# Graph attention with a residual norm on eight cores: head 0 is attended among the late projections, the bias is added to the residual, and parts of x's preparation change engines

## The chip, the cores and the metric

One Trainium2 chip, one program on all 8 cores. Each core computes 768 of the 6144 rows of the output and reads everything it needs for that itself; the cores do not exchange data. The metric is device microseconds of the slowest core. A comparison counts as faster or slower here only beyond 2%.

PE is TensorE, PEld its weight loads, DVE VectorE, ACT ScalarE, POOL GpSimd, SP the engine that issues all transfers.

## What is computed

```python
h = (x @ W.T + b).reshape(N, H, DH).transpose(1, 0, 2)      # N 6144, H 8, DH 64
a = jnp.einsum('hnd,hdk->hnk', h, aw)
scores = leaky_relu(a[:, :, 0][:, :, None] + a[:, :, 1][:, None, :], 0.2)
p = softmax(where(adj > 0, scores, NEG)); p = where(adj > 0, p, 0)
out = einsum('hij,hjd->hid', p, h)                          # back to (N, 512)
return layernorm(x + out)
```

The softmax rows sum to one, so the bias of h passes through the attention unchanged.

## The kernel before

**The units of work.** The 6144 nodes j are 48 tiles of 128. A core holds its own 768 rows i as six blocks of 128. Exponentials are factored: for a head and a tile, the attention weights of 128 j by 768 i are `max(s_i, r_j) * mask`, one tile of "words", each a 32 bit word whose halves are a bf16 leading part and an f16 rest. TensorE multiplies the words of a tile with that tile's values (64 columns and a denominator, each as lead and rest, 130 columns) and adds up over the 48 tiles in PSUM: 12 matmuls per tile and head (lines 340 and 342), 48 tiles, 8 heads.

**Stage 1, scores (to about 75 us).** x arrives by SP in 48 loads of 256 KB into `XS` = 8 slots. ACT writes the f16 lead of each tile (`lead_x`, line 404), POOL the f16 rest, x minus lead (`rest_x`, line 703), DVE the largest |x| (`top_x`, line 483). A slot is loaded again when the rest and the maximum are done. TensorE scores each tile (`score_tile`, lines 269 and 271) and projects 15 "early" tiles among them (`project_tile`, line 284: twelve matmuls of 512 columns): four ahead of the scores, one after each tile of `PROJECTS_AT`. DVE takes each projection out of PSUM, scales it by 1/W_SCALE and adds the bias (`take_h`, line 494). Before the first score, TensorE makes the score weights (`make_score_weights`, lines 255 and 258), which need w_n, aw and b_col from DRAM; b_col is issued last of the three.

**Stage 2, late projections (about 80 to 168 us).** Maxima over everything give scale factors (lines 572 to 600), then `pack` turns s and r into words (lines 501 to 509). TensorE projects the other 33 tiles, over four PSUM banks. For each, DVE runs `take_h`, and for two tiles at a time, in the order of the tiles, `scale_values` (line 515, from SBUF into a ring `y` of `YS` = 4); ACT writes their f16 lead (`lead_values`, line 408), POOL their rest (`rest_values`, line 708). ACT also makes the 48 masks from adjacency tiles of 384 KB (`make_mask`, line 366), which SP loads into 4 slots after all of x. Of head 0, only the first words are made in this stage.

**Stage 3, heads 0 to 7 (168 to about 403 us).** For each head and tile, either DVE makes the word tile in one instruction (`make_word`, line 524), or ACT does in two (`excess`, line 376, and `lift`, line 382) and POOL applies the mask (`mask_word`, line 698). `POOL_TILES` gives POOL 17, 16, 17, 16, 17, 16, 17 and 18 of a head's 48 tiles. ACT lifts a tile only after it has issued the excess of its next one ("held"). Words lie in a ring of `RING` = 15 slots, freed tile by tile by TensorE (`tiles_done`). The order of each engine's stream is written out by hand. At tile 12 of head h+1 ACT takes head h's sums out of PSUM (`take_sums`, line 416), at 15 and 29 POOL adds and divides them (`add_parts`, lines 717 and 721; `add_head`, lines 726 and 730), into the residual `res`. Head 7 ends with a norm of `res` and the stores.

Of the kernel before, what the change touches and what calls it, by code (L numbers as in the profile page):

```python
# [8 lines left out]
F_OUT = HEADS * DH  # L9
# [22 lines left out]
PROJECTED_EARLY = FIRST + len(PROJECTS_AT)  # L32
CONVERTS = 2
YS = 4
S_WORDS_AT = 24
AHEAD = 5
WORDS_AHEAD = 7
EDGE = 9
GROUP = 12
GROUPS = TILES // GROUP  # L40
# [7 lines left out]
PS_H = 4  # L48
# [8 lines left out]
TINY = 1e-30  # L57
LAST = (HEADS - 1) * DH
# [7 lines left out]
def masks_by(i):  # L66

    return -(-(i + 1) * TILES // (TILES - AHEAD))

# [6 lines left out]
def attend_block(nc, ctx, t):  # L76
# [27 lines left out]
    bias_max, part_max, all_max = sb("bias_max", [P, 1]), sb("part_max", [P, STATS]), sb("all_max", [P, STATS])  # L104
# [7 lines left out]
    with ExitStack() as front:  # L112
        def fsb(name, shape, d=f32):
            return front.enter_context(nc.sbuf_tensor(name, shape, d))
        x_in = fsb("x_in", [P, XS, KB, P])
        score = fsb("score", [P, TILES, SC])
        r_arg, r_expo, r_lead = (fsb(n, [P, TILES * HEADS]) for n in ("r_arg", "r_expo", "r_lead"))
        fsb("between", [P, (RING - RAW) * ROWS - XS * KB * P - TILES * SC - 3 * TILES * HEADS])
        raw = fsb("raw", [P, RAW, ROWS], i32)
    word = sb("word", [P, RING, ROWS])  # L120
    with ExitStack() as front:
        w_parts = front.enter_context(nc.sbuf_tensor("w_parts", [P, 2, KB, F_OUT], f16))
        bias_row = front.enter_context(nc.sbuf_tensor("bias_row", [P, F_OUT], f32))
    res = sb("res", [P, RT, F_OUT])

# [20 lines left out]
    ps_h = [acc[k // BANKS][:, k % BANKS, :] for k in range(PS_H)]  # L146
# [16 lines left out]
    x_led, x_split = sem("x_led"), sem("x_split")  # L163
# [16 lines left out]
    res_loaded = sem("res_loaded")  # L180
# [10 lines left out]
    with nc.Block() as block:  # L191

        @block.sync
        def _(sp):
            def load_x(i):

                if i >= XS:
                    sp.wait_ge(x_split, i - XS + 1)
                    sp.wait_ge(x_maxed, i - XS + 1)
                sp.dma_start(x_in[:, i % XS, :, :], t["x_t"][i]).then_inc(x_loaded[i % XS], 16)  # L200

            def load_raw(i):
                if i >= RAW:
                    sp.wait_ge(masks_made, i - RAW + 1)
                sp.dma_start(raw[:, i % RAW, :], adj_tiles[i]).then_inc(raw_loaded[i % RAW], 16)
# [6 lines left out]
            sp.dma_start(w_n, t["w_n"].rearrange("(b f) k -> f b k", f=P)).then_inc(wn_loaded, 16)  # L212
            sp.dma_start(aw_sb[:, :, :], t["aw"].rearrange("(b f) s -> f b s", f=P)).then_inc(small_loaded, 16)
            sp.dma_start(b_col[:, :], t["b_col"]).then_inc(small_loaded, 16)
            for i in range(FIRST, XS):
                load_x(i)
            sp.dma_start(bias_row[:, :], t["b"].broadcast_to([P, F_OUT])).then_inc(bias_loaded, 16)
# [18 lines left out]

            sp.wait_ge(projected, TILES)
            sp.wait_ge(h_out, TILES)
# [9 lines left out]
        def _(pe):  # L248
# [12 lines left out]

            def score_tile(i):
                pe.wait_ge(x_split, i + 1)
# [11 lines left out]
            def project_tile(i):  # L275
                pe.wait_ge(x_split, i + 1)
                if i >= PS_H:
                    pe.wait_ge(h_out, i - PS_H + 1)
                x = x_parts(i)
                for kb in range(KB):  # L280
                    if i == 0:
                        pe.wait_ge(w_split, kb + 1)
                    for x_part, w_part in ((0, 0), (0, 1), (1, 0)):
                        last = nc.tensor.matmul(ps_h[i % PS_H], x[:, x_part, kb, :], w_parts[:, w_part, kb, :],  # L284
# [21 lines left out]
            pe.wait_ge(ident_set, 1)  # L306
            for i in range(PROJECTED_EARLY, TILES):
                project_tile(i)
                if i == PROJECTED_EARLY:
                    pe.wait_ge(stats_set, 3)  # L310
                    nc.tensor.transpose(ps_top, part_max[:, :], ident[:, :]).then_inc(stats_turned, 1)
                    pe.wait_ge(tops_set, 1)
                    nc.tensor.transpose(ps_all, top[:, 0:1].broadcast_to([STATS, P]), ident[0:STATS, 0:STATS]
                                        ).then_inc(tops_spread, 1)
                if i == PROJECTED_EARLY + 4:
                    pe.wait_ge(words_packed, 1)
                    spread_words()

            def wait_word(h, k):
                if k in POOL_TILES[h]:  # L320
                    pe.wait_ge(pool_words, words_before(POOL_TILES, h, k) + 1)
                else:
                    pe.wait_ge(dve_words, words_before(DVE_TILES, h, k) + 1)

            for h in range(HEADS):
                own = acc[h % 2]

                if h < 2:
                    pe.wait_ge(h_out, TILES - PS_H + BANKS * (h + 1))
                else:  # L330
                    pe.wait_ge(sums_out, h - 1)

                def multiply(k, b):

                    hi, lo = halves((h * TILES + k) % RING)
                    v = values(k)[:, h, :]
                    for place in range(PER_BANK):
                        i = b * PER_BANK + place
                        out = own[:, b, place * PAIR:(place + 1) * PAIR]
                        nc.tensor.matmul(out, hi[:, i * P:(i + 1) * P], v, start=k == 0 and place == 0, stop=False,  # L340
                                         skip_group_check=True)
                        last = nc.tensor.matmul(out[:, COL:PAIR], lo[:, i * P:(i + 1) * P], v[:, 0:COL], start=False,  # L342
                                                stop=True, skip_group_check=True)
                    return last

                edge = EDGE if h == HEADS - 1 else 0
                for k in range(TILES - edge):
                    if h == 0:
                        pe.wait_ge(rests_split, k + 1)
                        pe.wait_ge(dens_split, k // GROUP + 1)  # L350
                    wait_word(h, k)
                    for b in range(BANKS):
                        last = multiply(k, b)
                    last.then_inc(tiles_done, 1)
                for b in range(BANKS if edge else 0):
                    for k in range(TILES - edge, TILES):
                        if b == 0:
                            wait_word(h, k)
                        last = multiply(k, b)
# [3 lines left out]
        def _(act):  # L363
            def make_mask(i):
                act.wait_ge(raw_loaded[i % RAW], slot_count(i, RAW))
                nc.scalar.activation(mask[:, i, :], raw[:, i % RAW, :], ACT.Sigmoid,  # L366
                                     bias=step[:, 0:1], scale=2 * HALF_STEP, saturate=False).then_inc(masks_made, 1)

            def excess(h, k):

                n = h * TILES + k
                if n >= RING:
                    act.wait_ge(tiles_done, n - RING + 1)
                if h == 0:
                    act.wait_ge(masks_made, k + 1 if k < RING - RAW else TILES)
                nc.scalar.activation(word[:, n % RING, :], s_sb[:, h % 2, :], ACT.Relu, bias=neg_r_word[:, k, h:h + 1]  # L376
                                     ).then_inc(excess_set, 1)

            def lift(h, k):
                out = word[:, (h * TILES + k) % RING, :]  # L380
                act.wait_ge(excess_set, words_before(POOL_TILES, h, k) + 1)
                nc.scalar.activation(out, out, ACT.Identity, bias=r_word[:, k, h:h + 1]).then_inc(maxed, 1)  # L382
# [23 lines left out]
            def lead_values(i):  # L406
                act.wait_ge(scaled, i + 1)
                nc.scalar.activation(values(i)[:, :, 0:DH], y[:, i % YS, :, :], ACT.Copy).then_inc(leads_split, 1)  # L408
                if i % GROUP == GROUP - 1:

                    own = slice(i - GROUP + 1, i + 1)
                    act.wait_ge(den_set, 1)
                    nc.scalar.activation(every_value[:, own, :, DH], den_g[:, own, :], ACT.Copy).then_inc(dens_led, 1)
# [9 lines left out]
            act.wait_ge(step_set, 1)  # L423
            masks = 0
            for i in range(1, TILES):
                lead_x(i)
            act.wait_ge(args_set, 1)
# [4 lines left out]
            for i in range(TILES):  # L432
                while masks < min(TILES, masks_by(i)):
                    make_mask(masks)
                    masks += 1
                if i == S_WORDS_AT:
                    take_words()
                if i == TILES - AHEAD:

                    act.wait_ge(words_packed, 3)  # L440
                    act.wait_ge(x_split, TILES)
                    act.wait_ge(s_placed, 1)
                if i >= TILES - AHEAD:
                    excess(0, POOL_TILES[0][i - TILES + AHEAD])
                lead_values(i)
                if i >= TILES - AHEAD:
                    lift(0, POOL_TILES[0][i - TILES + AHEAD])
            for h in range(HEADS):
                act.wait_ge(s_placed, h + 1)
                held = None  # L450
                for k in range(TILES):
                    if h + 1 < HEADS and k == PLACE_AT:
                        place_words(h + 1)
                    if k in POOL_TILES[h][0 if h else AHEAD:]:
# [4 lines left out]
                    if h and k == TAKE_AT:  # L459
# [20 lines left out]
        def _(dve):  # L480
            def top_x(i):
                dve.wait_ge(x_loaded[i % XS], slot_count(i, XS))
                nc.vector.tensor_reduce(x_max[:, i:i + 1], x_in[:, i % XS, :, :], AX.XY, ALU.max, apply_absolute_value=True  # L483
# [308 lines left out]
```

## Time and profile before

| | us |
|---|---|
| median of 3 runs | 420.94 |
| lowest, highest | 420.44, 433.8 |
| the profiled execution | 417.69 |
| span of its slowest core, core 0 | 415.6 |
| spans of the eight cores | 408.8 to 415.6 |

The trace is of the profiled execution. All rows are of core 0, unless a row names another. Times in a row count from the start of the span. The 2.1 us between the span and the execution's time lie around the first and last instruction.

Of core 0's span, the engines are busy: PE 87%, DVE 90%, ACT 82%, POOL 84%. Groups of instructions name tiles as out<-in, with partitions x elements. "x250" is a count.

### The profile page before, as it was taken

Reading aid. Unit: us, or ns where it says so; the run is one execution under the profiler, and the core shown is the slowest. Engines: PE = TensorE matmul, PEld = TensorE weight load, DVE = VectorE, ACT = ScalarE, POOL = GpSimd, SP = SyncE. Lnnn points to the kernel's source line nnn. Section 1 sums busy time; section 2 is a strip of 40 time slices with the busy share of each in tenths; the row PEclk is TensorE's granted clock in tenths of the full one; section 3 lists DMA queues with packets and bytes.
Section 4 is the critical chain, followed back from the end, with each engine's and each line's share of the span. In section 5 each row is a group of like instructions: output and inputs, shape, how many; then the busy total and the mean of one; then the engine's idle time right before and its main releaser. Section 6 shows DMA issues by size and latency. Waiting matters only on the chain.

```text
span 415.6 us, 12976 instructions; the slowest of 8 cores (408.8 to 415.6 us)
## 1 busy us (share of the span) xinstructions
PE 362.5 (87%) x5617; PEld 279.0 (67%) x5617; DVE 372.0 (90%) x519; ACT 342.8 (82%) x450; POOL 349.3 (84%) x272
## 2 busy tenths in 40 slices
PE   2898999899999899998889989889989889798790
PEld 0364555344433344798879889889989889797780
DVE  2439997599998979999999999999999999999965
ACT  4171754178999987899999999999999999999953
POOL 1387999246989877989899999998999999999971
PEclk9968999899999999999999999989999999999987
DMA  8955988066888960401001001010000010000004
GB/s 195 260 181 146 272 249 270 31 186 185 273 282 257 286 204 38 153 5 39 3 3 39 3 4 40 3 38 6 3 39 4 3 39 3 2 4 2 3 2 151
DMA packets 18520, 40.60 MB, mean 98 GB/s; under 512 B 2544, under 2 KB 2592, under 8 KB 18464
## 3 DMA queue, kind: packets, MB, share of 16 engines
q1 hardware_dynamic: 18464, 39.78, 31.8%
q8 instruction: 44, 0.72, 0.7%
q14 instruction: 12, 0.10, 0.1%
HBM read 38.18 MB, written 1.60 MB: 96 GB/s over the span
## 4 chain that ended last, share of the span: by engine, by line
DVE 33%; POOL 23%; ACT 15%; PE 10%; DMA 9%; issue 6%; SPq 1%; POOLq 0%; DVEq 0%; ACTq 0%
DVE word L524 26%; POOL word L698 13%; POOL place L703 8%; PE acc L284 7%; ACT word L376 6%; DMA raw<-adj_t_dram 4%; ACT word L382 4%; DMA b_col<-b_col_dram 3%; DVE y L515 3%; ACT mask L366 3%; DVE place L494 2%; DMA x_in<-x_t_dram 1%; ACT place L408 1%; PE s_ps L255 1%; PE acc L340 1%
## 5 line engine op out<-in xcount | busy, mean ns | idle before, releaser
L340 PE MATMUL acc<-place,word 128*128 128x130 f16 x2304 | 210.1, 222 | 26.5 <-POOL word L698 26.4
L524 DVE SCALAR_TENSOR_TENSOR word<-s_ps,r_word,mask 128x768 f32<-128x768 f32 x250 | 232.6, 1008 | 0.0
L340 PEld LDWEIGHTS acc<-place,word 128*128 128x128 bf16 x2304 | 203.0, 98 | 32.8 <-POOL word L698 28.8
L698 POOL TENSOR_TENSOR word<-word,mask 128x768 f32<-128x768 f32 x134 | 207.9, 1582 | 6.7 <-ACT word L382 4.1
L342 PE MATMUL acc<-place,word 128*128 128x65 f16 x2304 | 208.6, 194 | 0.0
L342 PEld LDWEIGHTS acc<-place,word 128*128 128x128 f16 x2304 | 202.9, 99 | 0.1
L284 PE MATMUL acc<-w_parts,place 128*128 128x512 f16 x576 | 136.7, 397 | 11.6 <-DVE w_parts L530 8.3
L376 ACT ACTIVATE word<-s_sb,neg_r_word 128x768 f32<-128x768 f32 x134 | 122.9, 922 | 0.9 <-PE acc L342 0.9
L382 ACT ACTIVATE word<-word,r_word 128x768 f32<-128x768 f32 x134 | 123.0, 923 | 0.0
L284 PEld LDWEIGHTS acc<-w_parts,place 128*128 128x128 f16 x576 | 56.7, 101 | 83.9 <-issue 16.5
L708 POOL TENSOR_TENSOR place<-y,place 128x512 f16<-128x512 f32 x48 | 62.4, 1312 | 26.6 <-ACT place L408 26.3
L703 POOL TENSOR_TENSOR place<-x_in,place 128x512 f16<-128x512 f32 x48 | 53.9, 1158 | 19.5 <-ACT place L404 19.5
L404 ACT ACTIVATE place<-x_in 128x512 f16<-128x512 f32 x48 | 30.0, 630 | 33.7 <-DMA x_in<-x_t_dram 32.9
L515 DVE TENSOR_TENSOR y<-place,scaled_g 128x512 f32<-128x512 f32 x48 | 51.6, 1100 | 3.1 <-POOL place L708 2.5
L366 ACT ACTIVATE mask<-raw,step 128x768 fp8e4<-128x768 int32 x48 | 44.6, 935 | 3.5 <-DMA raw<-adj_t_dram 3.3
L483 DVE TENSOR_REDUCE x_max<-x_in 128x1 f32<-128x512 f32 x48 | 32.2, 676 | 5.8 <-DMA x_in<-x_t_dram 5.8
L494 DVE SCALAR_TENSOR_TENSOR place<-acc,bias_row 128x512 f32<-128x512 f32 x48 | 32.7, 682 | 5.1 <-PE acc L284 5.0
L408 ACT ACTIVATE place<-y 128x512 f16<-128x512 f32 x48 | 29.7, 618 | 8.7 <-DVE y L515 8.4
L269 PE MATMUL s_ps<-wa_parts,place 128*128 128x32 f16 x192 | 11.9, 177 | 3.7 <-DVE score L488 1.9
L269 PEld LDWEIGHTS s_ps<-wa_parts,place 128*128 128x128 f16 x192 | 11.1, 96 | 5.6 <-POOL place L703 3.7
L488 DVE TENSOR_REDUCE score<-s_ps 128x16 f32<-128x32 f32 x48 | 8.3, 181 | 6.1 <-PE s_ps L271 6.1
L271 PE MATMUL s_ps<-wa_parts,place 128*128 128x16 f16 x192 | 11.7, 169 | 0.0
(85 smaller groups left out, 107.1 us busy)
## 6 DMA issues: line engine op xcount, KB each, us to landing
raw<-adj_t_dram SPq DMA_DIRECT2D x48, 384.0 KB, 4.6
x_in<-x_t_dram SPq DMA_DIRECT2D x48, 256.0 KB, 4.7
s_sb<-s_rows_dram SPq DMA_DIRECT2D x7, 384.0 KB, 3.5
res<-x_dram SPq DMA_DIRECT2D x1, 1536.0 KB, 7.2
out_dram<-res SPq DMA_DIRECT2D x6, 256.0 KB, 2.3
place<-w_t_dram SPq DMA_DIRECT2D x4, 256.0 KB, 6.6
place<-w_n_dram SPq DMA_DIRECT2D x1, 1024.0 KB, 11.3
bias_row<-b_dram SPq DMA_DIRECT2D x1, 256.0 KB, 13.8
```

The costliest lines, as they stand in the source:

```text
L284: last = nc.tensor.matmul(ps_h[i % PS_H], x[:, x_part, kb, :], w_parts[:, w_part, kb, :], start=kb == 0 and x_part + w_part == 0, stop=kb ...
L340: nc.tensor.matmul(out, hi[:, i * P:(i + 1) * P], v, start=k == 0 and place == 0, stop=False, skip_group_check=True)
L342: last = nc.tensor.matmul(out[:, COL:PAIR], lo[:, i * P:(i + 1) * P], v[:, 0:COL], start=False, stop=True, skip_group_check=True)
L366: nc.scalar.activation(mask[:, i, :], raw[:, i % RAW, :], ACT.Sigmoid, bias=step[:, 0:1], scale=2 * HALF_STEP, saturate=False).then_inc(ma ...
L376: nc.scalar.activation(word[:, n % RING, :], s_sb[:, h % 2, :], ACT.Relu, bias=neg_r_word[:, k, h:h + 1]).then_inc(excess_set, 1)
L382: nc.scalar.activation(out, out, ACT.Identity, bias=r_word[:, k, h:h + 1]).then_inc(maxed, 1)
L494: nc.vector.scalar_tensor_tensor(out=projections(i), in0=ps_h[i % PS_H].rearrange("p (h d) -> p h d", h=HEADS), scalar=1.0 / W_SCALE, in1= ...
L515: nc.vector.tensor_tensor(y[:, i % YS, :, :], projections(i), scaled_g[:, i, :].unsqueeze(2).broadcast_to([P, HEADS, DH]), ALU.mult).then_ ...
L524: nc.vector.scalar_tensor_tensor(out=word[:, n % RING, :], in0=s_ps[h % 2][:, 0:ROWS], scalar=r_word[:, k, h:h + 1], in1=mask[:, k, :], op ...
L698: nc.gpsimd.tensor_tensor(tile, tile, mask[:, k, :], ALU.mult).then_inc(pool_words, 1)
L703: nc.gpsimd.tensor_tensor(x[:, 1, :, :], x_in[:, i % XS, :, :], x[:, 0, :, :], ALU.subtract).then_inc(x_split, 1)
L708: nc.gpsimd.tensor_tensor(own[:, :, COL:COL + DH], y[:, i % YS, :, :], own[:, :, 0:DH], ALU.subtract).then_inc(rests_split, 1)
```

## The change

**Head 0 among the late projections.** Stage 2 is now `LATE` = 33 steps j, each projecting tile 15 + j. In the order `VALUES_AT`, late tiles 15 to 18 come first, then early and late tiles in turn, then 34 to 47. Step j scales, leads and rests one tile (j < 4), two (4 to 18), one (19 to 32). From step 8, TensorE also attends head 0 after each projection: two tiles a step to step 18, then 23 tiles over 14 steps, 45 in all. The words of head 0 keep seven tiles ahead of that. The late projections use two PSUM banks from tile 19 on (`BANK_OF`), because the other two collect head 0, and a bank is free when its tile has been scaled. In head 0 POOL has 12 tiles (`TWELVE`, the first is 17), DVE 36. Masks and adjacency loads follow `VALUES_AT`, two masks a step, three before the exponentials. The words of head 0 use 11 slots up to word 36.

**Late tiles are scaled from PSUM.** `take_h` is gone for them; 1/W_SCALE goes into `scaled_g`. For the 15 early tiles ACT copies the projection (`take_h` on ACT, without bias).

**The bias joins the residual.** POOL adds `bias_row` to `res` in six instructions of 128x512 f32, at tiles 2, 6, 10, 14, 18 and 22 of head 2. `bias_max` and its reduction are gone.

**x's rest parts.** Every fourth `rest_x` is DVE's. `top_x` now reads the f16 leads of two tiles at once (24 instructions in place of 48), and an x slot waits for the rest alone.

**Start.** aw and b_col are issued before w_n. Denominators are split in 15 small groups in place of 4.

```diff
-POOL_TILES = (SEVENTEEN, SIXTEEN, SEVENTEEN, SIXTEEN, SEVENTEEN, SIXTEEN, SEVENTEEN, EIGHTEEN)
+TWELVE = (17, 20, 23, 26, 29, 31, 34, 36, 39, 41, 44, 46)
+POOL_TILES = (TWELVE, SIXTEEN, SEVENTEEN, SIXTEEN, SEVENTEEN, SIXTEEN, SEVENTEEN, EIGHTEEN)
+VALUES_AT = tuple(range(EARLY, EARLY + LEADING)) + tuple(
+    k for i in range(EARLY) for k in (i, EARLY + LEADING + i)) + tuple(range(2 * EARLY + LEADING, TILES))
+BANK_OF = tuple(k % PS_H if k < EARLY + LEADING else PS_H // 2 + k % 2 for k in range(TILES))
+ATTENDS_FROM, ATTENDS_FAST, ATTENDS_UNTIL = 8, 19, 45
...
 SP
-                if i >= XS:
-                    sp.wait_ge(x_split, i - XS + 1)
-                    sp.wait_ge(x_maxed, i - XS + 1)
+                if i >= XS and (i - XS) % DVE_REST_EVERY == DVE_REST_EVERY - 1:
+                    sp.wait_ge(x_split_dve, dve_rests(i - XS + 1))
+                elif i >= XS:
+                    sp.wait_ge(x_split, pool_rests(i - XS + 1))
...
 TensorE
+            for j in range(LATE):
+                project_tile(EARLY + j)
+                if j == 0:
+                    find_tops()
+                if j == SPREAD_AT:
+                    pe.wait_ge(words_packed, 1)
+                    spread_words()
+                if j == ATTENDS_FROM:
+                    pe.wait_ge(scaled, LEADING)
+                for m in range(attended, attended_by(j)):
+                    attend(0, m)
+                attended = attended_by(j)
+            for m in range(attended, TILES):
+                attend(0, m)
...
 ScalarE
+                if taken < EARLY and i >= (TAKES_FIRST + taken if taken < FIRST else PROJECTS_AT[taken - FIRST] + TAKES_AFTER):
+                    take_h(taken)
+                    taken += 1
...
+            for j in range(LATE):
+                for m in values_of_step(j):
+                    lead_values(m)
+                if j == S_WORDS_AT:
+                    take_words()
+                for i in range(masks, masks_by(j)):
+                    make_mask(i)
...
+                for m in range(seen, words_by(j)):
+                    if m in POOL_TILES[0]:
+                        excess(0, m)
+                        if held is not None:
+                            lift(0, held)
+                        held = m
...
 VectorE
+            def scale_values(m):
+                i = VALUES_AT[m]
+                if i < EARLY:
+                    dve.wait_ge(h_out, i + 1)
+                    own = projections(i)
+                else:
+                    dve.wait_ge(projected, i + 1)
+                    own = ps_h[i].rearrange("p (h d) -> p h d", h=HEADS)
+                if m >= YS:
+                    dve.wait_ge(rests_split, m - YS + 1)
...
 GpSimd
+            def add_bias(k):
+                pool.wait_ge(res_loaded, 16)
+                pool.wait_ge(bias_loaded, 16)
+                pool.wait_ge(heads_added, 1)
+                nc.gpsimd.tensor_tensor(res[:, k, :], res[:, k, :], bias_row[:, :], ALU.add).then_inc(biased, 1)
```

## Rows read from the trace of the kernel before

**Rows 1.** Busy us, share of the span and instructions, by engine
```profile
PE 362.5 (87%) x5617; PEld 279.0 (67%) x5617; DVE 372.0 (90%) x519; ACT 342.8 (82%) x450; POOL 349.3 (84%) x272
```
**Rows 2.** Busy time by stretch: PE, PEld, DVE, ACT, POOL, then clock, DMA share, GB/s
```profile
42.00:65.00 23.00, 23.00 (x278) 13.06 (x277) 21.65 (x56) 14.66 (x24) 22.48 (x21) 1.00 0.88 252
65.00:75.40 10.40, 8.63 (x131) 5.32 (x130) 6.32 (x21) 3.15 (x5) 9.93 (x9) 1.00 0.80 253
80.27:168.25 87.98, 84.69 (x392) 37.85 (x392) 81.64 (x105) 75.89 (x110) 66.71 (x52) 1.00 0.66 202
168.25:197.90 29.65, 26.83 (x586) 26.02 (x585) 29.62 (x33) 28.57 (x36) 27.81 (x19) 1.00 0.22 70
198.00:230.00 32.00, 28.12 (x636) 27.47 (x633) 32.00 (x37) 32.00 (x41) 30.64 (x23) 1.00 0.05 15
```
**Rows 3.** Who waited for whom from 200 to 405 us
```profile
PE acc L340 <- POOL word L698: 23.6, 34, 1.7
POOL word L698 <- ACT word L382: 3.0, 6, 1.1
```
**Rows 4.** Timeline of the scoring stage: start, length, engine and line, idle before
```profile
20.65 3.75 PE L255 MATMUL s_ps<-aw_sb,place 128*128 128x16 f32 x32 [1.51 <-DMA b_col<-b_col_dram]
31.49 0.19 DVE L488 TENSOR_REDUCE score<-s_ps 128x16 f32<-128x32 f32 x1 [4.32 <-PE s_ps L271]
34.62 4.39 PE L284 MATMUL acc<-w_parts,place 128*128 128x512 f16 x12
69.58 2.75 PE L284 MATMUL acc<-w_parts,place 128*128 128x512 f16 x12
75.39 0.19 DVE L488 TENSOR_REDUCE score<-s_ps 128x16 f32<-128x32 f32 x1 [0.92 <-PE s_ps L271]
75.20 4.44 PE L284 MATMUL acc<-w_parts,place 128*128 128x512 f16 x12
```
**Rows 5.** Chain that ended last: a merged piece of POOL
```profile
42.52 32.42 POOL place L703 x29
```
**Rows 6.** Timeline of DVE: start of stage 2, packing the words
```profile
86.28 1.05 DVE L501 TENSOR_SCALAR s_arg<-s_expo 128x48 f32<-128x48 f32 x1
90.63 0.96 DVE L501 TENSOR_SCALAR r_arg<-r_expo 128x384 f32<-128x384 f32 x1
94.53 1.29 DVE L515 TENSOR_TENSOR y<-place,scaled_g 128x512 f32<-128x512 f32 x2
```
**Rows 7.** Durations in ns, min/median/max, by line; L698 from 161 to 174 us
```profile
L515 DVE TENSOR_TENSOR y<-place,scaled_g x48: 675/1006/1628, 84.3 to 170.1; 128x512 f32<-128x512 f32 x48
L494 DVE SCALAR_TENSOR_TENSOR place<-acc,bias_row x48: 673/679/693, 31.6 to 169.4; 128x512 f32<-128x512 f32 x48
L708 POOL TENSOR_TENSOR place<-y,place x48: 1112/1197/1629, 86.2 to 173.0; 128x512 f16<-128x512 f32 x48
L698 POOL TENSOR_TENSOR word<-word,mask x4: 2005/2014/2023, 161.8 to 171.0; 128x768 f32<-128x768 f32 x4
L408 ACT ACTIVATE place<-y x48: 607/614/632, 85.5 to 171.6; 128x512 f16<-128x512 f32 x48
L366 ACT ACTIVATE mask<-raw,step x48: 918/922/1080, 83.8 to 155.8; 128x768 fp8e4<-128x768 int32 x48
```
**Rows 8.** Timeline from head 0 to head 7: DVE, ACT and POOL
```profile
171.51 39.86 DVE L524 SCALAR_TENSOR_TENSOR word<-s_ps,r_word,mask 128x768 f32<-128x768 f32 x43
197.21 0.92 ACT L382 ACTIVATE word<-word,r_word 128x768 f32<-128x768 f32 x1
199.69 0.80 ACT L416 ACTIVATE sums<-acc 128x780 f32<-128x780 f32 x1
202.21 3.22 POOL L698 TENSOR_TENSOR word<-word,mask 128x768 f32<-128x768 f32 x2 [0.79 <-ACT word L382]
215.31 0.94 POOL L730 TENSOR_TENSOR res<-res,sums 128x384 f32<-128x384 f32 x1
393.11 9.13 POOL L698 TENSOR_TENSOR word<-word,mask 128x768 f32<-128x768 f32 x6
```

More of the change, by code:

```diff
@@ L57 @@
 TINY = 1e-30
+ROUNDED_UP = 1.0 + 2.0 ** -9
 LAST = (HEADS - 1) * DH
@@ L275, in project_tile @@
             def project_tile(i):
-                pe.wait_ge(x_split, i + 1)
-                if i >= PS_H:
-                    pe.wait_ge(h_out, i - PS_H + 1)
+                wait_x(i)
+                holder = max((k for k in range(i) if BANK_OF[k] == BANK_OF[i]), default=None)
+                if holder is not None and holder < EARLY:
+                    pe.wait_ge(h_out, holder + 1)
+                elif holder is not None:
+                    pe.wait_ge(scaled, PLACE_OF[holder] + 1)
                 x = x_parts(i)
@@ L325, in _ @@
[L325 to L329, printed above, removed]
+                if j == ATTENDS_FROM:
[5 more added lines that the diff above has]
+                attend(0, m)
+            for h in range(1, HEADS):
+                if h == 1:
+                    pe.wait_ge(scaled, TILES)
@@ L330, in _ @@
                 else:
                     pe.wait_ge(sums_out, h - 1)
[L333 to L344, printed above, removed]
@@ L346, in _ @@
-                edge = EDGE if h == HEADS - 1 else 0
[L347 to L354, printed above, removed]
+                edge = EDGE if h == HEADS - 1 else 0
+                for m in range(TILES - edge):
+                    attend(h, m)
@@ L355, in _ @@
                 for b in range(BANKS if edge else 0):
-                    for k in range(TILES - edge, TILES):
+                    for m in range(TILES - edge, TILES):
                         if b == 0:
-                            wait_word(h, k)
-                        last = multiply(k, b)
+                            wait_word(h, m)
+                        last = multiply(h, m, b)
                     last.then_inc(banks_done, 1)
@@ L404, in lead_x, with take_h, lead_values @@
                 nc.scalar.activation(x_parts(i)[:, 0, :, :], x_in[:, i % XS, :, :], ACT.Copy).then_inc(x_led, 1)
[L406 to L413, printed above, removed]
+            def take_h(i):
+                act.wait_ge(projected, i + 1)
+                if i < FIRST:
+                    act.wait_ge(scored, i + 1)
+                act.wait_ge(x_maxed, i // 2 + 1)
+                nc.scalar.activation(projections(i), ps_h[i].rearrange("p (h d) -> p h d", h=HEADS), ACT.Copy).then_inc(h_out, 1)
+            def lead_values(m):
+                act.wait_ge(scaled, m + 1)
+                nc.scalar.activation(values(VALUES_AT[m])[:, :, 0:DH], y[:, m % YS, :, :], ACT.Copy).then_inc(leads_split, 1)
+                for after, first, end in DEN_GROUPS:
+                    if after == m:
+                        act.wait_ge(den_set, 1)
+                        nc.scalar.activation(every_value[:, first:end, :, DH], den_g[:, first:end, :], ACT.Copy).then_inc(dens_led, 1)
             def take_sums(h, b=slice(0, BANKS)):
@@ L631, in _ @@
[L631 to L638 removed]
+                if j == ATTENDS_FROM - 1:
+                    dve.wait_ge(words_packed, 3)
+                    dve.wait_ge(x_split, pool_rests(TILES))
+                    dve.wait_ge(s_placed, 1)
```

377 lines of the change are left out of this document (220 added, 157 removed).

## The prediction

> **What bounds the kernel now.** I read the page's busy shares first, then the busy time by stretch, the waits, and single timelines. No engine is busy over 90% of the span [rows 1], so the bound changes from stage to stage.
>
> In the scoring stage TensorE has no gap from 42 to 65 us, but from 65 to 75.4 it is busy for only 8.63 of 10.40 us while POOL is nearly full [rows 2]. POOL's 29 rests run without a gap from 42.5 to 74.9 us, 32.42 / 29 = 1.12 us each [rows 5]. So both are near the limit, and POOL sets the last score at 75.4 [rows 4]. From 80.3 to 168.2, stage 2, TensorE is busy for 84.7 of 88.0 us and DVE for 81.6. In head 0 DVE is full, and from 198 us on DVE and ACT are full and POOL has 30.6 of 32 us [rows 2]. TensorE waits 23.6 us for POOL's words there, and POOL only 3.0 us for ACT [rows 3]. The three makers of words are the bound together, and TensorE has about 10% left.
>
> **The scoring stage.** POOL now has 36 rests and DVE 12. Four tiles cost POOL 3 x 1.12 = 3.4 us. The shortest `scale_values` takes 0.675 us and the longest 1.628, and POOL's words beside them take 2.01 us [rows 7], against 9.13 / 6 = 1.52 later [rows 8]: with two inputs in SBUF the two engines hold each other up. If DVE's rest (0.65, as the shortest scaling) does the same, four tiles cost POOL 4.0 us, 1.0 a tile. TensorE already needs, from the projection at 34.62 to the end of the one at 69.58 (+ 2.75), 37.7 us for eleven projections and 35 scores, 1.08 a tile; 1.8 us of it are there because the first took 4.39 us [rows 4] instead of 12 x 84.69 / 392 = 2.6 [rows 2]. So TensorE is the bound.
>
> Where does it start? The score weights waited for b_col to 20.65, 1.51 us after TensorE was free [rows 4]. With b_col first, w_n is last; I take half, 0.8 us, of 0 to 1.5. Between the first score (31.0, read out at 31.49) and the projection at 34.62 lie 3.6 us [rows 4], in which TensorE waits for DVE, whose `take_h` (0.68 each) stands among the scores; ACT does it now, and I count 1.5. So the projection starts at 30.2 + 1.5 = 31.7 and the eleventh ends at 69.4. The last scores, with ACT's last copy, lead and rest of tile 47, add 1.3 to 2.5 us, and a first projection at full clock would give back up to 1.8: last score at 70.7. Then projection 15 runs beside the maxima. It took 4.44 us after TensorE had idled [rows 4]; at 2.6 it ends with the maxima, so from the last score to the second late projection I count 3.3 us instead of the 4.9 from 75.4 to 80.3. That is at **74.0, 6.3 us earlier** (bounds 3 and 8). The longer wait of loads for `top_x` goes too, at no price, as TensorE covers it.
>
> **Stage 2 and head 0.** It took 80.3 to 197.9, 117.6 us. A projection is 2.6 us; a tile of head 0 is 12 of the 586 matmuls in 26.83 us [rows 2], 0.55 us.
> - Steps 1 to 9 hang on DVE: scale factors until 2.6 us, four scalings, the first pack (86.28 to 88.8, 2.5 us), the second (90.63 to 94.53, 3.9 us) [rows 6], and scalings of two tiles a step, at 0.68 from PSUM (`take_h`, which reads PSUM, never leaves 0.673 to 0.693) and about 1.1 from SBUF [rows 7]; then seven words at 39.86 / 43 = 0.93 [rows 8]. Projection 25 needs step 8 scaled, which stands behind the seven words: it starts 29.5 us in. TensorE alone would be there at 26.
> - Steps 10 to 18: 9 x (2.6 + 1.1) = 33.3 us. DVE has 0.68 + 1.1 + 1.86 = 3.6 us a step, level with TensorE. From step 12 on ACT has about 4.1 us (two leads, two masks, two thirds of an excess and a lift for each of two tiles) and POOL 4.1 (two rests at 1.12, two thirds of a word, the small denominators, and DVE's turns on SBUF). Seven steps at 0.4 over TensorE: 3 us, bounds 0 and 6.
> - Steps 19 to 32: 14 x 2.6 + 23 x 0.55 = 49 us, the others being below that. The three last tiles: 1.6.
>
> Sum 29.5 + 33.3 + 3 + 49 + 1.6 = 116 us, so head 0 ends at **190.0** instead of 197.9. What disappears, 33 `take_h` of 0.68 us, was DVE's, and TensorE becomes the bound at once; hence only 1.6 us. The early `take_h`, 15 copies on ACT, lie in its idle time of the scoring stage (busy 14.7 of 23 us [rows 2]); without that cover they are 9 us.
>
> **Heads 1 to 7.** By 190 the words of head 1 are made up to where ACT must take head 0's sums. It takes them at once, at 190.2, before at 199.69: 9.5 us gained. POOL's next word starts 2.5 us later, as before (202.21) [rows 8], so at 192.7. From there to the end of its last word, 393.11 + 9.13 = 402.2, POOL needed 200.0 us. Six bias additions come on top. None is in the trace; by elements (512) they lie between `res<-res,sums` (384, 0.94 us, of which 0.04 overlap) and a word (768, 1.52) [rows 8], so 1.11 us each, 6.7 us (bounds 5.4 and 9.1). POOL, now behind ACT, stops waiting for it: 2.2 of the 3.0 us [rows 3] come back. Its last word ends at 192.7 + 200.0 + 6.7 - 2.2 = 397.2. Behind it wait TensorE, and through the ring DVE and ACT, which by themselves would be 9.5 us early. The tail from 402.2 to 415.6 is unchanged.
>
> Total: 415.6 - 9.5 + 6.7 - 2.2 = **410.6 us** of span, 5.0 less. The profiled execution's 417.69 is 3.3 below the median of 420.94; on the median's footing the forecast is **415.9 us**.
>
> **A rule against the change.** The trace shows a scaling stretched from 0.675 to 1.628 us beside POOL [rows 7]. The Trainium skill (SBUF — State Buffer, section "SBUF: two separate sides") says that a DVE operation with two SBUF inputs and a GpSimd operation that reads SBUF exclude each other for the whole instruction, and the trace agrees. By that rule the twelve rests on DVE give POOL back 12 x (1.12 - 0.65) = 5.6 us; without it they would give 13.4.
>
> **Rivals.**
> 1. *The bias is covered.* If POOL catches up within the ring (15 tiles, about 9 us), DVE and ACT set the end: -9.5, 411.4 us. For it: TensorE's spare 10%. Against: POOL idles for only 1.4 of 32 us [rows 2]. With stage 2 at TensorE's own pace as well, 408.4.
> 2. *Handoffs stall stage 2.* Once around: projection 2.6, scaling 0.7, two leads 1.2, two masks 1.8 [rows 7], excess and lift at 0.92 each [rows 8] (a lift waits for the next POOL tile), POOL's word 2.0, two rests 2.4, a scaling 1.1: 13.6 us. The ring of four `y` and the two PSUM banks let this span four steps, 3.4 a step and hidden. If it spans three, 4.5 a step: 0.8 x 11 = 9 us more, 424.9, within 2%.
> 3. *The scoring stage hardly shrinks.* POOL at over 1.1 us a tile, or the loads, which already take 0.88 of the DMA time [rows 2]: 4 of the 6.3 us are lost, 419.9.
> 4. *Slower.* The circle of 2 closed over two steps: 6.8 us a step, 3.1 x 11 = 34 us more, 450. It makes the kernel slower by over 2% from 4.9 us a step on. Against it: the order lets two steps pass between a rest and the scaling that needs its slot.
>
> **How the numbers follow.** Forecast (413.5 to 418.5) 0.43; rival 1 0.22, and 0.05 with the faster stage 2; rival 2 0.12; rival 3 0.13; rival 4 0.05. Faster by over 2% is below 412.5: most of rival 1, all of its second form, a little of the forecast, 0.29. Slower, above 429.4: rival 4 and the far end of rival 2, 0.07. Within 2%: 0.64. (2% is about what a measurement of this kernel can tell from no change.) The range of 408 to 422 leaves out rivals 2 and 4 and the far edge of rival 1, about 0.2.
>
> **What the profile will show.** Right: the last score near 70.7; the second late projection at 74; TensorE full from there to 190; `scale_values` from `acc` at 0.68; `take_sums` at 190; in head 2 six POOL additions of 1.1 us, TensorE waiting for POOL behind them, and DVE with idle time in heads 2 to 7. Wrong: TensorE waiting for DVE's scalings or for words between 105 and 140 us (rivals 2, 4); POOL's rests of x without a gap beyond 72 us (rival 3); no more waiting for POOL in head 2 than before (rival 1). What would most upset the forecast is the stall per step in stage 2, which I have put at 0.4 us.

## The result, and the profile after

The changed kernel takes 429.49 us (median of 4 runs, 428.52 to 429.81), the kernel before 421.56 beside it: a ratio of 1.0193, 95% interval 1.016 to 1.0227. It is slower, by about 2%; the interval does not tell whether by more than the 2% that count here. The forecast was 415.9 us, and 429.49 lies outside its range of 408 to 422. Here and below medians are over all executions and ratios leave out the slow ones, in which the cores of a die run at a lower clock whatever the kernel. The profiled execution took 428.52 us. Its slowest core is core 2, and all rows of after are of that core. Span and granted clock of the fastest and the slowest core:

```profile
core 0: 420.6 us, clock 0.974
core 2: 426.5 us, clock 0.959
```

The other six lie between 421.5 and 425.2 us. The page's busy row:

```profile
PE 365.2 (86%) x5617; PEld 280.9 (66%) x5617; DVE 344.4 (81%) x463; ACT 344.6 (81%) x468; POOL 329.7 (77%) x272
```

DVE has 28 us less to do than before [rows 1], POOL 20 us less, and the span is 10.9 us longer. PE and ACT have only 2 to 3 us more: the time is waiting. The busy time by stretch tells where (columns as in [rows 2]; the third stretch runs from the second late projection to the end of head 0, the last one is head 2):

```profile
42.00:65.00 23.00, 22.81 (x275) 12.94 (x274) 22.95 (x43) 16.85 (x32) 22.03 (x18) 1.00 0.88 244
65.00:70.80 5.80, 4.67 (x63) 2.75 (x62) 5.49 (x14) 4.65 (x7) 3.45 (x4) 0.97 0.95 315
74.88:204.16 129.28, 114.52 (x971) 65.80 (x971) 87.36 (x115) 96.66 (x146) 80.27 (x78) 0.94 0.50 151
231.90:267.70 35.80, 26.70 (x580) 25.25 (x578) 31.28 (x35) 30.58 (x37) 35.53 (x27) 1.00 0.04 14
```

In head 2, with its bias, POOL is full, and TensorE is busy for 26.7 of 35.8 us. The third row has no full engine. In its 129.3 us, TensorE idles for 14.8, and DVE, ACT and POOL for 30 to 50 each. Who waited for whom there, from 75 to 204 us (total us, times, longest):

```profile
POOL word L815 <- ACT word L476: 29.5, 8, 6.0
ACT place L510 <- DVE y L637: 27.1, 18, 4.4
POOL place L825 <- ACT place L510: 25.5, 14, 10.1
DVE y L637 <- POOL place L825: 16.6, 5, 5.8
PE acc L414 <- POOL place L825: 6.5, 1, 6.5
PE acc L366 <- DVE y L637: 4.2, 3, 2.1
```

The first row is new. Before, heads 1 to 7 together had 3.0 us of it [rows 3]. With the second, third and fourth it makes a ring: POOL's word waits for ACT's lift (L476), ACT's lead (L510) for DVE's scaling (L637), the scaling for POOL's rest (L825), and the rest stands in POOL's stream behind the word. The timeline of POOL, then of ACT, where it begins:

```profile
129.41 1.55 POOL L815 TENSOR_TENSOR word<-word,mask 128x768 f32<-128x768 f32 x1 [4.76 <-ACT word L476]
130.91 2.20 POOL L825 TENSOR_TENSOR place<-y,place 128x512 f16<-128x512 f32 x2
138.31 1.54 POOL L815 TENSOR_TENSOR word<-word,mask 128x768 f32<-128x768 f32 x1 [5.19 <-ACT word L476]
139.81 2.19 POOL L825 TENSOR_TENSOR place<-y,place 128x512 f16<-128x512 f32 x2
147.20 1.55 POOL L815 TENSOR_TENSOR word<-word,mask 128x768 f32<-128x768 f32 x1 [2.19 <-ACT word L476]
```
```profile
124.06 0.92 ACT L470 ACTIVATE word<-s_sb,neg_r_word 128x768 f32<-128x768 f32 x1
124.89 1.13 ACT L510 ACTIVATE place<-y 128x512 f16<-128x512 f32 x2
125.93 1.74 ACT L460 ACTIVATE mask<-raw,step 128x768 fp8e4<-128x768 int32 x2
127.58 0.92 ACT L470 ACTIVATE word<-s_sb,neg_r_word 128x768 f32<-128x768 f32 x1
128.41 0.92 ACT L476 ACTIVATE word<-word,r_word 128x768 f32<-128x768 f32 x1
136.49 0.92 ACT L470 ACTIVATE word<-s_sb,neg_r_word 128x768 f32<-128x768 f32 x1
137.31 0.92 ACT L476 ACTIVATE word<-word,r_word 128x768 f32<-128x768 f32 x1
142.58 1.23 ACT L510 ACTIVATE place<-y 128x512 f16<-128x512 f32 x2 [4.35 <-DVE y L637]
```

The excess (L470) of the first POOL tile is done at 125. ACT holds its lift until it has issued the excess of the next POOL tile, which belongs to the next step and stands behind that step's leads and masks: 128.41. POOL stood idle for 4.76 us, though the two leads of 124.89 were there for it from 126.0 on. Then the ring is closed, and two turns of it take 8.9 us each (129.41, 138.31, 147.20). In the last steps it closes once more. The last POOL tile has no next one, so its excess of 184.53 is lifted only behind the last lead, at 194.92; POOL waits 6.00 us for it, and TensorE 6.5 us for the last three rests behind it. ACT, then POOL:

```profile
184.53 0.92 ACT L470 ACTIVATE word<-s_sb,neg_r_word 128x768 f32<-128x768 f32 x1
194.92 0.92 ACT L476 ACTIVATE word<-word,r_word 128x768 f32<-128x768 f32 x1
```
```profile
195.92 1.56 POOL L815 TENSOR_TENSOR word<-word,mask 128x768 f32<-128x768 f32 x1 [6.00 <-ACT word L476]
197.43 3.27 POOL L825 TENSOR_TENSOR place<-y,place 128x512 f16<-128x512 f32 x3
```

There is a second price. TensorE's granted clock falls to 0.50, its lower level of 1.2 GHz, behind the first stalls (it had been busy for 7.62 of 11.70 us). It falls again in the last one (it had been busy for 3.56 of 6.00 us when it stopped for 6.5) and stays there into head 1:

```profile
131.60:143.30 11.70, 7.62 (x78) 4.44 (x76) 5.30 (x6) 5.89 (x9) 6.51 (x8) 0.95 0.44 136
143.30:148.60 5.30, 5.30 (x15) 2.00 (x16) 4.71 (x5) 5.30 (x10) 3.12 (x3) 0.50 0.45 147
191.00:197.00 6.00, 3.56 (x36) 2.10 (x34) 3.45 (x5) 2.99 (x6) 1.08 (x1) 0.98 0.20 22
197.00:206.90 9.90, 5.84 (x72) 5.87 (x73) 7.65 (x9) 7.33 (x10) 8.60 (x9) 0.50 0.53 187
```

In the chain that ended last, the projection that starts at 143.30 is a piece of 5.28 us, the next one of 2.59:

```profile
143.30 5.28 PE acc L366 x12
149.34 2.59 PE acc L366 x12
```

The Trainium skill (TensorE: Matmul & The Clock Gate, section "What's actually happening") says that the throttled state is the default and that activity releases it. These rows agree, with 0.50 behind the stalls, and the 2.7 us come from them alone.

The other steps came nearer to the forecast. Durations by line (ns, min/median/max), then ACT's sums of head 0, then POOL's next word and its first bias addition:

```profile
L637 DVE TENSOR_TENSOR y<-acc,scaled_g x33: 676/684/692, 77.5 to 193.5; 128x512 f32<-128x512 f32 x33
L637 DVE TENSOR_TENSOR y<-place,scaled_g x15: 674/1125/1612, 85.2 to 144.0; 128x512 f32<-128x512 f32 x15
L837 POOL TENSOR_TENSOR res<-res,bias_row x6: 1278/1287/1304, 231.4 to 249.7; 128x512 f32<-128x512 f32 x6
```
```profile
204.19 0.82 ACT L517 ACTIVATE sums<-acc 128x780 f32<-128x780 f32 x1 [2.57 <-PE acc L416]
```
```profile
206.74 3.23 POOL L815 TENSOR_TENSOR word<-word,mask 128x768 f32<-128x768 f32 x2 [1.30 <-ACT word L476]
231.45 1.28 POOL L837 TENSOR_TENSOR res<-res,bias_row 128x512 f32<-128x512 f32 x1
232.69 1.56 POOL L815 TENSOR_TENSOR word<-word,mask 128x768 f32<-128x768 f32 x1
```

### The profile page after: what moved, and what is told of

It is laid out like the page before. It is cut to its first block, busy times and chain, and to the rows that moved or that the text cites. A ratio compares the mean times of both kernels' runs of the same rounds, so it can differ in the third digit from the quotient of the medians.

```text
span 426.5 us, 12904 instructions; the slowest of 8 cores (420.6 to 426.5 us)
## 1 busy us (share of the span) xinstructions
PE 365.2 (86%) x5617; PEld 280.9 (66%) x5617; DVE 344.4 (81%) x463; ACT 344.6 (81%) x468; POOL 329.7 (77%) x272
## 3 DMA queue, kind: packets, MB, share of 16 engines
q1 hardware_dynamic: 18464, 39.78, 31.5%
## 4 chain that ended last, share of the span: by engine, by line
POOL 33%; PE 29%; ACT 18%; issue 9%; DVE 6%; DMA 4%; POOLq 0%; SPq 0%; DVEq 0%
POOL word L815 24%; PE acc L366 19%; ACT word L470 8%; ACT word L476 6%; PE acc L414 5%; DVE word L647 3%; DVE y L637 3%; PE acc L416 2%; POOL place L825 2%; DMA raw<-adj_t_dram 2%; DMA place<-w_t_dram 2%; POOL res L837 2%; POOL place L820 1%; POOL res L856 1%; PE s_ps L348 1%
## 5 line engine op out<-in xcount | busy, mean ns | idle before, releaser
L647 DVE SCALAR_TENSOR_TENSOR word<-s_ps,r_word,mask 128x768 f32<-128x768 f32 x255 | 239.4, 1007 | 6.5 <-PE acc L416 6.5
L815 POOL TENSOR_TENSOR word<-word,mask 128x768 f32<-128x768 f32 x129 | 198.0, 1567 | 32.8 <-ACT word L476 31.7
L366 PE MATMUL acc<-w_parts,place 128*128 128x512 f16 x576 | 141.6, 401 | 11.7 <-DVE w_parts L653 7.5
L470 ACT ACTIVATE word<-s_sb,neg_r_word 128x768 f32<-128x768 f32 x129 | 118.8, 925 | 5.2 <-PE acc L416 5.2
L476 ACT ACTIVATE word<-word,r_word 128x768 f32<-128x768 f32 x129 | 118.2, 921 | 0.0
L366 PEld LDWEIGHTS acc<-w_parts,place 128*128 128x128 f16 x576 | 55.9, 102 | 78.5 <-issue 15.9
L825 POOL TENSOR_TENSOR place<-y,place 128x512 f16<-128x512 f32 x48 | 54.2, 1147 | 25.5 <-ACT place L510 25.5
L820 POOL TENSOR_TENSOR place<-x_in,place 128x512 f16<-128x512 f32 x36 | 43.4, 1233 | 23.8 <-ACT place L498 23.7
L510 ACT ACTIVATE place<-y 128x512 f16<-128x512 f32 x48 | 29.0, 624 | 27.1 <-DVE y L637 27.1
L637 DVE TENSOR_TENSOR y<-acc,scaled_g 128x512 f32<-128x512 f32 x33 | 22.5, 685 | 29.9 <-PE acc L366 24.1
L602 DVE TENSOR_REDUCE x_max<-place 128x2 f32<-128x1024 f16 x24 | 28.9, 1206 | 0.1
L637 DVE TENSOR_TENSOR y<-place,scaled_g 128x512 f32<-128x512 f32 x15 | 17.4, 1160 | 10.8 <-POOL place L825 10.8
L506 ACT ACTIVATE place<-acc 128x512 f32<-128x512 f32 x15 | 9.0, 598 | 14.4 <-PE acc L366 9.6
L607 DVE TENSOR_TENSOR place<-x_in,place 128x512 f16<-128x512 f32 x12 | 13.5, 1122 | 3.2 <-ACT place L498 3.2
L517 ACT ACTIVATE sums<-acc 128x780 f32<-128x780 f32 (+1 forms) x9 | 6.6, 738 | 10.0 <-PE acc L416 9.9
L348 PEld LDWEIGHTS s_ps<-wa_parts,place 128*128 128x128 f16 x192 | 10.9, 96 | 3.2 <-POOL place L820 1.1
```

The source lines that it names most:

```text
L366: last = nc.tensor.matmul(ps_h[i], x[:, x_part, kb, :], w_parts[:, w_part, kb, :], start=kb == 0 and x_part + w_part == 0, stop=kb == KB - ...
L470: nc.scalar.activation(word[:, slot_of(n), :], s_sb[:, h % 2, :], ACT.Relu, bias=neg_r_word[:, tile_at(h, m), h:h + 1]).then_inc(excess_se ...
L510: nc.scalar.activation(values(VALUES_AT[m])[:, :, 0:DH], y[:, m % YS, :, :], ACT.Copy).then_inc(leads_split, 1)
L637: nc.vector.tensor_tensor(y[:, m % YS, :, :], own, scaled_g[:, i, :].unsqueeze(2).broadcast_to([P, HEADS, DH]), ALU.mult).then_inc(scaled, 1)
L647: nc.vector.scalar_tensor_tensor(out=word[:, slot_of(n), :], in0=s_ps[h % 2][:, 0:ROWS], scalar=r_word[:, k, h:h + 1], in1=mask[:, k, :], ...
L815: nc.gpsimd.tensor_tensor(tile, tile, mask[:, tile_at(h, m), :], ALU.mult).then_inc(pool_words, 1)
```

## The experiments

Below, "the stage" is the time from the second late projection to the end of head 0, and "the heads" the time from there to the end of the span. Before, the stage took 116.7 to 120.8 us on the eight cores and the heads 216.8 to 218.1; after, 127.7 to 129.3 and 221.1 to 223.8. Both are read from the profiled executions. All ratios are to the kernel before, timed beside each batch (418.59, 419.56 and 417.24 us).

**1. No held lift in head 0.** In both loops of ScalarE over head 0's words (the lift behind the second loop goes as well):

```diff
                         excess(0, m)
-                        if held is not None:
-                            lift(0, held)
-                        held = m
+                        lift(0, m)
```

> Only change against the changed kernel: in head 0 ACT lifts each POOL tile right behind its excess, instead of holding the lift until the next POOL tile's excess, which in stage 2 stands one to two steps later. Theory 1 (the held lift): POOL stands before a word whose lift is not issued yet, with the rests of the next step queued behind it; TensorE's gaps of 4 to 7 us near 131, 143, 149 and 195 us are that. Then the stretch from the second late projection to the end of head 0 falls from about 127 us (medians of the cores 127.0) to 115 to 118, and the time by 9 to 12 us, to 418 to 421. Theory 2 (the work of a step is too much for ACT and POOL, about 4.1 us each against TensorE's 3.7): nothing of it goes, because the work is the same, 0 to 2 us.

Measured: 416.6 us, ratio 0.9958 (0.9927 to 0.9989). The stage takes 114.0 to 115.3 us, 14 less than after and a little less than expected. The heads take 223.5 to 226.4, some 2 more, which lie in head 1: 29.6 to 32.2 us in place of 27.7. A likely reason is that in the changed kernel the makers of words run ahead while TensorE stands before the end of head 0; no run tests it. The busy row of the slowest core, 7, in the stage, and its waits from 74 to 190 us:

```profile
74.51:189.78 115.27, 110.52 (x971) 64.19 (x971) 82.13 (x111) 95.13 (x144) 78.02 (x76) 0.99 0.55 159
```
```profile
POOL word L810 <- ACT word L476: 12.1, 9, 2.9
DVE y L632 <- POOL place L820: 4.3, 5, 1.5
```

The longest wait for a lift is halved, scalings wait 4.3 us for rests in place of 16.6, and the mean clock is 0.99 in place of 0.94. The work is the same. So the order of two of ScalarE's instructions is what cost the stage its time.

**2. POOL's words of head 0 two steps later, behind the rests.** The lift is held as in the changed kernel.

```diff
-                for m in range(seen, words_by(j)):
+                for m in range(seen, words_by(j - 2)):
                     if m in POOL_TILES[0]:
                         mask_word(0, m)
-                seen = max(seen, words_by(j))
+                seen = max(seen, words_by(j - 2))
```

> Only change: POOL takes the mask multiplications of step j behind the rests of step j + 2; ACT still holds its lifts. Theory 1: the rests no longer queue behind a missing lift, so the stretch loses most of its stalls as well, 8 to 12 us, although words come later. Theory 2: no change. If the first kernel of this job gains and this one does not, the late words themselves are what TensorE misses, and not the rests.

Measured: 426.52 us, ratio 1.0191 (1.0151 to 1.023). The stage takes 124.9 to 126.3 us, 3 less than after, where 8 to 12 less were expected. The waits of core 1 in the stage, and its busy row behind the longest:

```profile
POOL word L815 <- ACT word L476: 8.4, 5, 3.5
PE acc L414 <- POOL word L815: 5.1, 1, 5.1
PE acc L414 <- POOL place L825: 4.8, 2, 4.4
DVE y L637 <- POOL place L825: 1.5, 3, 0.5
```
```profile
136.40:141.90 5.50, 5.50 (x40) 2.66 (x38) 0.88 (x2) 1.66 (x4) 3.66 (x3) 0.66 0.37 136
```

In the middle of the stage the rests are out of the ring (scalings wait 1.5 us for them in place of 16.6), but the words themselves now reach TensorE late, and the clock is 0.66 behind that stall. At the end a rest still stands behind the last word, and TensorE waits 4.4 us for it. Moving GpSimd's end of the handoff helps little while ScalarE's end is held.

**3. All 48 words of head 0 on VectorE.** The rest is the changed kernel.

```diff
-POOL_TILES = (TWELVE, SIXTEEN, ...
+POOL_TILES = ((), SIXTEEN, ...
```

> The changed kernel, with all 48 words of head 0 on VectorE, so that no word of head 0 is handed from ScalarE's excess and lift to GpSimd; heads 1 to 7 as they are. VectorE gets 12 words of 0.93 us more. Theory (the stage is held up by the handoff of ScalarE's held words to GpSimd, and not by the amount of work): from the second late projection to the end of head 0 the slowest core takes 114 to 120 us in place of 128, although the fullest engine has 11 us more to do, and the time is 416 to 421. Rival (the stage is long because VectorE's or all engines' work does not fit beside the projections): 128 us or more, and the time is 429 or more.

Measured: 416.67 us, ratio 0.9954 (0.9921 to 0.9987); the stage takes 113.8 to 115.5 us. Core 3:

```profile
74.36:188.74 114.38, 109.88 (x972) 63.55 (x972) 91.70 (x122) 75.84 (x119) 59.20 (x64) 1.00 0.56 155
```

DVE does 10 us more than in experiment 1 (91.7 against 82.1), ACT and POOL 19 less each, and the stage is the same to 1 us: TensorE, busy for 109.9 of 114.4 us, bounds it. So DVE's work is not the cause, and experiment 1, which leaves all work as it is, says the same of ACT's and POOL's. What is left is the handoff.

**4. Head 0 behind the projections**, in the order of before, with every other edit kept.

```diff
 def attended_by(j):
-    if j < ATTENDS_FROM:
-        return 0
-    ...
+    return 0
 def words_by(j):
-    return attended_by(j) + WORDS_AHEAD if j >= ATTENDS_FROM - 1 else 0
+    return WORDS_AHEAD if j >= LATE - WORDS_AHEAD else 0
```

> Head 0 is not attended among the projections: all 48 tiles stand behind the last projection, and its words are made from the seventh to last step on, with 7 tiles ahead. All else as changed (late tiles from PSUM, bias on POOL, 12 and 36 tiles in head 0). Theory 1: what remains in stage 2 is TensorE's own time, 33 projections of 2.6 us, then head 0 at DVE's pace, 29 words of 0.93: 86 + 28 = 114 us where the changed kernel needs 127 and the kernel before 118. Head 1 then starts without words in hand, which costs 4 to 6 us of it. Time 420 to 424, faster than the changed kernel. Theory 2: the projections are then as slow as before too (over 95 us), and the time is 428 or more. If attending early were worth what the change takes it for, this kernel would be 10 us slower.

Measured: ratio 1.0184 (1.0136 to 1.0231), from 425.09 and 426.79 us. The stage takes 121.9 to 124.2 us. My theory of 114 us, and of a time of 420 to 424, misses, and the stage is longer than before. Core 2 from 75 to 198 us, and POOL's first word of head 0:

```profile
DVE y L641 <- POOL place L829: 16.8, 16, 2.3
PE acc L370 <- DVE y L641: 7.2, 10, 2.8
POOL word L819 <- ACT word L480: 6.4, 5, 4.3
PE acc L418 <- POOL word L819: 0.8, 2, 0.5
```
```profile
175.53 1.57 POOL L819 TENSOR_TENSOR word<-word,mask 128x768 f32<-128x768 f32 x1 [4.25 <-ACT word L480]
```

Two scalings, one of them from SBUF, and two rests a step, spread over the attended tiles in the changed kernel, here come at the pace of bare projections, and TensorE waits for the bank, 7.2 us in all. The held lift has no part in that: the last projection starts at 165.66 and POOL's first word stands behind it, at 175.53, and TensorE waits only 0.8 us for POOL's words. Experiment 1 attends head 0 between the projections with its lifts issued at once, and its stage is about 8 us shorter. So with this order of values attending early is worth having, once the lifts are not held.

**5. The bias left out** (the output lacks it), in the changed kernel and on top of experiment 1.

```diff
-                    if h == 2 and k in BIASED_AT:
-                        add_bias(BIASED_AT.index(k))
```

> The six additions of the bias to the residual are left out (the output lacks the bias). Theory A (they are exposed on POOL, which sets the pace of heads 1 to 7): head 2 falls from 35.8 us to 28.7, and the time by 6 to 7.5 us, to about 422.5. Theory B (covered by the ring): head 2 looks long but later heads would be as long without it; under 2 us.

> As e1_lift_now without the addition of the bias (its output lacks the bias). This is the least that any place of the addition can give. In the changed kernel leaving it out gave 7 us. If GpSimd's work is the bound here too, 6.5 us less than e1_lift_now, about 410; if the earlier end of head 0 has used up the room of another engine (VectorE or ScalarE), 3 us or less, 413 or more, and e5_lift_now_dve_bias is then close to the floor.

Measured: 422.49 us, ratio 1.0101 (1.0071 to 1.0132), and 409.95 us, ratio 0.9837 (0.9775 to 0.9899), both as expected. The heads take 214.7 to 217.5 us in place of 221.1 to 223.8, and 216.8 to 219.9 in place of 223.5 to 226.4: about 6.5 us in both. Without the bias head 2 takes 28.8 us, with DVE and ACT full again and POOL nearly:

```profile
231.23:260.01 28.78, 25.84 (x580) 25.11 (x578) 28.78 (x33) 28.78 (x36) 28.30 (x21) 1.00 0.06 17
```

**6. Where the bias costs least**, each on top of experiment 1: on DVE in head 2; on POOL, one addition in each of heads 2 to 7; on DVE in the same places. The second (the waits that it moves are left out here):

```diff
-                    if h == 2 and k in BIASED_AT:
-                        add_bias(BIASED_AT.index(k))
+                    if h >= 2 and k == BIASED_AT[0]:
+                        add_bias(h - 2)
```

> Each lift of head 0 is issued right behind its excess, as in e1_lift_now, and the six bias additions of head 2 are VectorE's in place of GpSimd's. Theory (from the second late projection on the three makers of words are the bound together, and GpSimd has the least room in head 2): the additions cost VectorE about 0.7 to 1.2 us each, 4 to 7 us in head 2, which ScalarE's and GpSimd's words of the ring cover in part; GpSimd loses 7.4 us of work; head 2 falls from about 36 us to 29 to 32, and the time to 410 to 413, 0.98 to 0.985 of the kernel before. Rival (the engines take turns, so an addition costs the same anywhere): VectorE becomes late by as much, TensorE waits for its words in head 2, and the time stays at 415 to 417.

> As e1_lift_now (416.6 us, 0.9958 of the kernel before), but GpSimd adds the bias in one instruction in each of heads 2 to 7 and not in six of head 2. Theory (GpSimd's words bound every head, so that its additions count wherever they stand): head 2 falls from 35.6 to about 30.5 us, heads 3 to 7 grow by 1.2 us each, and the time is within 1.5 us of e1_lift_now. Rival (the ring of 15 tiles takes up one addition of 1.24 us and not six): 4 to 6 us less, 411 to 413.

> As e8_bias_spread_pool, but the six additions are VectorE's. e5_lift_now_dve_bias gained 3 us in head 2 and gave back 1 to 2 of them by the end. Theory (the engines are full in every head, VectorE with the cheaper addition): within 1 us of e5_lift_now_dve_bias, 413 to 415, 0.986 to 0.991 of the kernel before. Rival (single additions are covered by the ring): 409 to 412.

Measured: 414.27 us, ratio 0.9892 (0.9849 to 0.9934); 414.15, ratio 0.9933 (0.9902 to 0.9964); 416.67, ratio 0.995 (0.991 to 0.999). The first and the third miss the times that their theories gave, and the second lies between its theory and its rival. The third's times spread from 412.2 to 421.0, and its profile is of one of the short ones (413.31). The intervals of the three and of experiment 1 overlap, so which place is best stays open. In head 2 the first version, on DVE, wins 3 us (32.7 in place of 35.8) and gives back about 1 by the end. The heads take 220.1 to 223.8 us in the three profiles, against 216.8 to 219.9 without any bias and 223.5 to 226.4 in experiment 1: wherever it stands, most of the addition counts. The six additions of the first:

```profile
L760 DVE TENSOR_TENSOR res<-res,bias_row x6: 675/1054/1724, 217.5 to 235.4; 128x512 f32<-128x512 f32 x6
```

**7. All rest parts of x on GpSimd**, on top of experiment 1.

```diff
-DVE_REST_EVERY = 4
+DVE_REST_EVERY = 1000
...
 VectorE
-            rest_x(3)
...
-            rest_x(7)
```

> As e1_lift_now, but all 48 rest parts of x are GpSimd's. Theory (GpSimd set the end of the scoring stage, and the quarter given to VectorE is what brought it forward): GpSimd is without a gap again at 1.12 us a tile and the second late projection starts 3 to 5 us later than in e1_lift_now on the cores where it came early, so 2 to 4 us more time, 419 to 421. Rival (other edits of that stage brought it forward, the order of the first loads or the copies that left VectorE): within 1 us of e1_lift_now, 416 to 418.

Measured: 420.66 us, ratio 1.0037 (0.9998 to 1.0077), so 0.8% or 3.3 us (of the ratios) more than experiment 1, as expected. From the first score to the last it takes 44.3 to 44.4 us on all cores in place of 40.6 to 42.4, and POOL is full again, 15 rests in one piece:

```profile
59.18 16.75 POOL L813 TENSOR_TENSOR place<-x_in,place 128x512 f16<-128x512 f32 x15
```

The quarter on DVE is what shortened the scoring stage.

## Why the prediction was wrong, point by point

- **The scoring stage: right in mechanism and nearly in size.** 74.0 was forecast, 74.9 measured on the slowest core, and the last score came at 70.8 (70.7). From there I counted 3.3 us with projection 15 at 2.6; it took 4.44 us once more, and the step 4.1. The rest on DVE, which I put at 0.65 us (the row that I read has 0.675), took 0.681 to 1.569, and GpSimd's 1.148 to 1.665: the two do hold each other up. But 80.3 was core 0's, whose first score was read at 31.5 us; the other seven had it at 26.6 to 28.2 and were at the second late projection by 75.0 to 77.7. After, the first score comes at 26.7 to 31.3 and that projection at 70.4 to 76.1. Which core starts late changes from run to run, so of the 6.3 us of gain that I forecast (5.4 measured between the two slowest cores), about 3 are the stage's (experiment 7) and the rest is which core was slow. The half of w_n's wait that I counted can't be told from that spread.
- **Stage 2 and head 0: the step that failed.** The sum 29.5 + 33.3 + 3 + 49 + 1.6 = 116 us (116.4, added exactly) met 129.3. Its first term is exact: projection 25 started 29.5 us in (104.40). The term that failed is the stall, "seven steps at 0.4 over TensorE: 3 us, bounds 0 and 6". Without the held lift it is 0: the steps from 25 to 34 take 32.7 us in experiment 1, against 33.3 forecast without any stall. The terms behind come to 52.7 there and not 50.6, and the whole to 115.3. With the held lift the same steps take 38.9 us, the next 2.7 more at the lower clock, and the end another 5.4 (13.4 us from the start of the last projection, against 8.0): together 14, which I bounded by 6. TensorE stood for 1.6 and 2.0 us before words of head 0 and for 2.1 before a scaling between 129 and 143.3 us, a sign that the prediction had named against itself.
- **Why it was out of bounds.** I had the mechanism in rival 2, "a lift waits for the next POOL tile", but priced it as one lift in a circle of 13.6 us. The hold is no duration but a place in ScalarE's stream: in head 0 the next POOL tile belongs to another step, whose leads and masks stand ahead of it, and those leads wait for what POOL will do only after the word. In heads 1 to 7, where excess follows excess, POOL waited only 3.0 us for lifts before [rows 3]. Rival 2's price of 9 us gave 424.9; it had 0.12. It was the right one. Its 9 us cover the 6.2 that steps 25 to 34 lost, but neither the second closing at the end (5.4) nor the clock (2.7).
- **Rival 4 did not come about.** It needed all eleven steps at 4.9 us or more; two turns of 8.9 us were it, and the ring opened again when one tile a step was left.
- **Rival 1 fell:** the additions are not covered. 6.7 us were forecast, 6.5 measured. Each advances POOL's stream by 1.24 us (231.45 to 232.69) and not 1.11, 7.4 in all, and 0.9 us of them hide, so the size came out by two misses that cancel. The 2.2 us of waiting for ACT did not come back in full: 2.2 of 3.0 remain on core 2.
- **Rival 3 fell** for the size, though the loads are now the nearest limit: 0.95 of the DMA time from 65.0 to 70.8 us.
- **The handoff to head 1:** head 0 ended at 204.16 and ACT took its sums at 204.19, at once, as forecast (0.2 us); POOL's next word 2.5 us behind them, as forecast; its last ends 205.2 us later (204.5); the tail is 14.6 us (13.4).

The sum of the misses, from the second late projection, the stage, the sums, POOL's heads and the tail: 0.9 + 13.3 - 0.2 + 0.7 + 1.2 = 15.9, from 410.6 to the 426.5 of the span.

Even with the stage repaired the kernel gains only 0.4%: stage 2 gives about 4 us and scoring about 3, and the bias takes back about 6.5.

## What to carry to other kernels

A hold ("issue the second half of this one behind the first half of the next") costs little only where the next one follows at once. When work is interleaved from another chain, look for every held or deferred instruction and ask what now stands between its halves, and whether any of that waits, through any ring of buffers, for what is queued behind its consumer. And price a stall with the clock that TensorE loses behind it.

## What the runs showed of the hardware

A stall can cost more than its length: behind 11.7 us in which TensorE was busy for 7.62, its next twelve matmuls took 5.28 us at a granted clock of 0.50 and not 2.59. A 128x512 f32 addition of two SBUF tiles took 1.28 us on GpSimd and between 0.675 and 1.724 on VectorE beside GpSimd's words. The Trainium skill (SBUF — State Buffer, section "SBUF: two separate sides") says that a VectorE operation with two SBUF inputs and a GpSimd operation that reads SBUF exclude each other, the later one waiting for the whole of the first. The trace agrees: the shortest took 0.675 us, and the 1.05 us more of the longest fit inside the word of 1.56 us that it can stand behind. In the changed kernel's stage a scaling with both inputs in SBUF took 0.674 to 1.612 us, and one with an operand in PSUM stayed at 0.676 to 0.692.
